# A two-layer graph network with a final graph convolution: edge fields computed ahead of a gather, a two-level index search, and a first stage in another order

### Which function is being tuned?

```python
N, D, E = 3125, 128, 100000        # nodes, features, edges; dst is sorted
for l in range(2):                 # attention layers on x
    out_self = x @ Ws[l] + bs[l]
    neigh = x[src] @ Wn[l] + bn[l]
    score = sigmoid(x[dst] @ Wa[l, :D] + neigh @ Wa[l, D:] + ba[l])
    agg, ssum = segment_sum(neigh * score, dst), segment_sum(score, dst)
    x = layer_norm(gelu(out_self + agg / (ssum + 1e-6)) + x, gamma[l], beta[l])
x = layernorm(x0 + x)              # x0 is the input
h = x @ kernel
out = layernorm(x + relu(segment_sum(edge_weight * h[dst], src) + bias))
```

### Which lines change?

The edge arrays are loaded once, 800 edges to a partition, and row, tile, target and two halves of the scaled weight are computed there, five 16-bit fields to an edge; this table of ten bytes an edge is written to HBM and the gathers read 128 edges from it, at an index in 32-bit words. The index search compares the first target of each partition with the pair numbers once, and one matmul a column brings, for each pair, the targets of the 25 blocks of its partition, which are compared and summed on VectorE. The first three columns have a semaphore of their own: they are transposed and copied first, and their groups counted, while the other columns arrive. What is left of the node products and of the edge transposes ("units") is placed behind single groups, with ScalarE copying all of it out; a bias is added by a second matmul with one row. The seven "self" products of layer 0 become pieces between the attention steps. All loads are issued on one queue, and the flag that admits the fast path is computed behind the thirteenth group.

```diff
+        fetched = [score_bufs[:, 128 + c * 4 * PW:128 + (c + 1) * 4 * PW] for c in range(NEAR)]
+        fetched += [nb2[:, c * 4 * PW:(c + 1) * 4 * PW] for c in range(COLS - NEAR)]
+        def fields(words, n, f, dt):
+            return words.bitcast(dt).rearrange("p (k h) -> p k h", h=HW)[:, 0:n, f]
+        FAR = COLS - NEAR
+        near_words, far_words = score_bufs[:, 128:128 + NEAR * 4 * PW], nb2[:, 0:FAR * 4 * PW]
+        k0 = 128 + NEAR * 4 * PW
+        key16 = score_bufs[:, k0:k0 + COLS * SLOTS // 2].bitcast(BF16).rearrange("p (c e) -> p c e", c=COLS)
+        def array_of(a, c):
+            if a == 1:
+                return key16[:, c, :]
+            return fields(fetched[c], SLOTS, ROW if a == 0 else PART + a - 2, BF16 if a == 0 else F16)
...
-        blocks = nc.dram_tensor("edge_blocks", [LASTB + 1, 3 * SLOTS], I32).ap()
+        blocks = nc.dram_tensor("edge_blocks", [NBLK, PW], F32).ap()
+        block_words = blocks.rearrange("b (w o) -> (b w) o", o=1)
...
+        HALVES = ((NEAR, NEAR + 8), (NEAR + 8, COLS))
+        FIRST_UNITS = [("wide", u, 0) for u in range(5)]
+        AFTER = {0: [("wide", 5, 0), ("wide", 6, 0)], 1: [("wide", 7, 0), ("wide", 8, 0)]}
+        AFTER.update({2 + k: [("logit", q, 0) for q in (2 * k, 2 * k + 1)] for k in range(3)})
+        AFTER[5] = [("logit", 6, 0), ("edges", 0, HALVES[0])]
+        AFTER[6] = [("edges", 0, HALVES[1]), ("edges", 1, HALVES[0])]
+        AFTER[7] = [("edges", 1, HALVES[1])]
+        AFTER.update({8 + 2 * j + h: [("edges", 2 + j, ((0, 8), (8, COLS))[h])] for j in range(2) for h in range(2)})
+        UNITS = FIRST_UNITS + [u for g in sorted(AFTER) for u in AFTER[g]]
...
-            sp.dma_start(samp_i, dst.rearrange("(p b e) -> p b e", b=T, e=BLOCK)).then_inc(samp_in, 16)
-            for f, a in enumerate((src, dst, edge_weight.bitcast(I32))):
-                over = bass.AP(a.tensor, 0, [[BLOCK, LASTB + 1], [1, SLOTS]])
-                sp.dma_start(blocks[:, f * SLOTS:(f + 1) * SLOTS], over).then_inc(blocks_out, 16)
+            by_k = "(p k) -> p k"
+            sp.dma_start(dst_e, dst.rearrange(by_k, k=K)).then_inc(dst_in, 16)
+            sp.dma_start(prev_e[1:P], dst[0:E - K].rearrange(by_k, k=K)).then_inc(dst_in, 16)
+            sp.dma_start(src_e, src.rearrange(by_k, k=K)).then_inc(src_in, 16)
+            sp.dma_start(wgt_e, edge_weight.rearrange(by_k, k=K)).then_inc(wgt_in, 16)
+            sp.dma_start(xs[:], x.rearrange(tiles, p=P)).then_inc(x_in_s, 16)
+            for l in range(L):
+                sp.dma_start(wideN[:, l, 0:D], Wn[l]).then_inc(w_in[l], 16)
+                sp.dma_start(wa2[:, l, :], Wa[l, D:2 * D].partition_broadcast(D)).then_inc(w_in[l], 16)
+                sp.dma_start(wa1[:, l:l + 1], Wa[l, 0:D].unsqueeze(1)).then_inc(w_in[l], 16)
+                sp.dma_start(biasN[:, l, 0:D], bn[l].partition_broadcast(P)).then_inc(w_in[l], 16)
+                sp.dma_start(ba_b[:, l:l + 1], ba[l:l + 1].partition_broadcast(P)).then_inc(w_in[l], 16)
+                sp.dma_start(wideS[:, l, :], Ws[l]).then_inc(w_in[l], 16)
+                sp.dma_start(biasS[:, l, :], bs[l].partition_broadcast(P)).then_inc(w_in[l], 16)
+                sp.dma_start(gam[:, l, :], gamma[l].partition_broadcast(P)).then_inc(w_in[l], 16)
+                sp.dma_start(bet[:, l, :], beta[l].partition_broadcast(P)).then_inc(w_in[l], 16)
+            sp.dma_start(kern[:], kernel1).then_inc(w_in[L - 1], 16)
+            sp.dma_start(bi1[:], bias1.unsqueeze(1)).then_inc(w_in[L - 1], 16)
...
-            pool.wait_ge(blocks_out, 48)
+            pool.wait_ge(blocks_out, 16)
             pool.wait_ge(bidx_ok, 1)
             for c in range(COLS):
-                pool.indirect_dma_start(fetched[:, c].rearrange("p f e -> p (f e)"), None, blocks,
-                                        bass.IndirectOffsetOnAxis(bidx[:, c:c + 1], 0)).then_inc(fetch_in, 16)
-            pool.wait_ge(half_ok, 1)
-            pool.wait_ge(prep_ok[2], 1)
-            nc.gpsimd.tensor_tensor(e_f[5], e_f[4], e_16[2], ALU.subtract).then_inc(rest_ok, 1)
-            pool.wait_ge(prep_ok[3], 1)
-            nc.gpsimd.tensor_tensor(e_f[5], e_f[5], e_16[3], ALU.subtract).then_inc(rest_ok, 1)
+                pool.indirect_dma_start(fetched[c], None, block_words,
+                                        bass.IndirectOffsetOnAxis(bidx[:, c:c + 1], 0)).then_inc(near_in if c < NEAR else far_in, 16)
+            pool.wait_ge(half_ok, 3)
...
+        def node_product(pe, to, t, weights, bias):
+            pe.matmul(to, xT[:, t * P:(t + 1) * P], weights, start=True, stop=False)
+            return pe.matmul(to, ones_row, bias, start=False, stop=True)
+        def unit(pe, i):
+            kind, q, l = ALL_UNITS[i]
+            b = i % 4
+            if i >= 4:
+                pe.wait_ge(un_sb, i - 3)
+            if kind == "wide":
+                for t in range(3 * q, min(T, 3 * q + 3)):
+                    last = node_product(pe, ps[0:P, b, (t % 3) * NW:(t % 3 + 1) * NW], t, wideN[:, l, :], biasN[0:1, l, :])
+            elif kind == "self":
+                for t in span(q):
+                    last = node_product(pe, ps[0:P, b, (t % PER_BANK) * D:(t % PER_BANK + 1) * D], t, wideS[:, l, :], biasS[0:1, l, :])
+            elif kind == "logit":
+                n = len(span(q)) * P
+                last = pe.matmul(ps[0:P, b, 0:n], wa1_rep[:, l, :], xT[:, q * PER_BANK * P:q * PER_BANK * P + n], start=True, stop=True)
+            elif kind == "last":
+                for t in span(q):
+                    last = pe.matmul(ps[0:P, b, (t % PER_BANK) * D:(t % PER_BANK + 1) * D], xT[:, t * P:(t + 1) * P], kern[:],
+                                     start=True, stop=True)
+            else:
+                c0, c1 = l
+                if q == 1:
+                    pe.wait_ge(key_ok, 2)
+                else:
+                    pe.wait_ge(near_in, 16 * NEAR)
+                    pe.wait_ge(far_in, 16 * FAR)
+                for c in range(c0, c1):
+                    last = edge_transpose(pe, b, c - c0, q, c)
+            last.then_inc(un_ps, 1)
+        def edge_transpose(pe, b, k, a, c):
+            return pe.transpose(ps[:, b, :].bitcast(BF16 if a < 2 else F16)[:, k * 128:k * 128 + P], array_of(a, c),
+                                ident16[0:P, 0:P] if a < 2 else identh[0:P, 0:P])
...
+            if kind == "self" and l == 0:
+                for m, k in enumerate(t):
+                    last = node_product(pe, ps[0:P, b, m * D:(m + 1) * D], k, wideS[:, 0, :], biasS[0:1, 0, :])
+                last.then_inc(pc_ps, 1)
+                return
...
+            pe.wait_ge(above_ok, 1)
+            for c in range(COLS):
+                last = pe.matmul(ps[0:P, 7, c * (T + 1):(c + 1) * (T + 1)], above[:, c * P:(c + 1) * P], rise, start=True, stop=True)
+            last.then_inc(rows_ps, 1)
...
+            features_turned(0)
+            pe.wait_ge(w_in[0], LOADS[0])
+            pe.wait_ge(wide_ok, 1)
+            pe.wait_ge(half_ok, 3)
+            for i in range(len(FIRST_UNITS)):
+                unit(pe, i)
             pe.wait_ge(bidx_ok, 1)
-            pe.matmul(ps[0:1, 7, 0:1], caught[:, 0:1], ones[:], start=True, stop=False)
-            pe.matmul(ps[0:1, 7, 0:1], caught[:, 1:2], ones[:], start=False, stop=True).then_inc(sum_ps, 1)
-            pe.wait_ge(et_sb, 8)
+            pe.wait_ge(near_in, 16 * NEAR)
+            for a in range(2):
+                if a == 1:
+                    pe.wait_ge(key_ok, 1)
+                for c in range(NEAR):
+                    last = edge_transpose(pe, (7, 4)[a], c, a, c)
+                last.then_inc(near_ps, 1)
             pe.sem_inc(A_bank, FREE_A)
             for G in range(READY[0]):
                 count_group(pe, G)
+                for u in AFTER.get(G, []):
+                    unit(pe, UNIT_NO[u])
+            pe.wait_ge(near_sb, 2)
+            pe.wait_ge(caught_ok, 2)
+            pe.wait_ge(weights_ok, 1)
+            for k in range(3):
+                last = pe.matmul(ps[0:1, 7, 0:1], caught[:, k:k + 1], ones[:], start=(k == 0), stop=(k == 2))
+            last.then_inc(sum_ps, 1)
 
             fast = is_fast(pe)
...
+        def copy_unit(act, i):
+            kind, q, l = ALL_UNITS[i]
+            b = i % 4
+            act.wait_ge(un_ps, i + 1)
+            if kind == "wide":
+                n = min(3, T - 3 * q)
+                nc.scalar.copy(NB[0][:, 3 * q:3 * q + n, :], ps[0:P, b, 0:n * NW].rearrange("p (t d) -> p t d", d=NW)).then_inc(un_sb, 1)
+            elif kind in ("self", "last"):
+                t = span(q)
+                nc.scalar.copy(so[:, t.start:t.stop, :], ps[0:P, b, 0:len(t) * D].rearrange("p (t d) -> p t d", d=D)).then_inc(un_sb, 1)
+            elif kind == "logit":
+                n = len(span(q)) * P
+                nc.scalar.activation(ab[:, q * PER_BANK * P:q * PER_BANK * P + n], ps[0:P, b, 0:n], ACT.Identity, bias=ba_b[:, l:l + 1]).then_inc(un_sb, 1)
+            else:
```

(152 more changed lines are left out.)

265 lines of the change are left out of this document (61 added, 204 removed).

### Where does the old version spend its time?

One profiled execution on the slowest core, in us unless ns is written; L12 is line 12 of the kernel. 1 busy time (PEld: TensorE's weight loads), 2 busy tenths in 40 slices (PEclk: granted clock), 3 DMA queues, 4 the chain that ended last, 5 costly groups with the idle time before them and its releaser, 6 DMA issues.

```text
span 923.8 us, 21391 instructions
## 1 busy us (share of the span) xinstructions
PE 746.3 (81%) x8760; PEld 632.7 (68%) x8760; DVE 764.7 (83%) x1128; ACT 565.4 (61%) x1008; POOL 65.4 (7%) x69
## 2 busy tenths in 40 slices
PE   6582347787777868999988987599999999999992
PEld 2381347777777867999978886577777777777761
DVE  6055699998999988767788778988999999999946
ACT  0105757666777766877797876566555555555544
POOL 0053000000001000000011001200000000000003
PEclk9676558998999989999999999599999999999996
DMA  6521000000000001000000000000000000000002
GB/s 189 148 76 33 1 1 1 1 2 1 1 1 2 2 1 35 23 15 2 1 1 1 2 1 1 2 2 1 2 2 1 0 0 0 0 0 1 2 1 72
DMA packets 23860, 14.57 MB, mean 16 GB/s; under 512 B 2436, under 2 KB 23138, under 8 KB 23783
## 3 DMA queue, kind: packets, MB, share of 16 engines
q1 hardware_dynamic: 15833, 8.40, 3.1%
q10 hardware_dynamic: 5870, 2.57, 1.0%
q0 software_dynamic: 2080, 2.51, 1.0%
HBM read 11.86 MB, written 6.40 MB: 20 GB/s over the span
## 4 chain that ended last, share of the span: by engine, by line
DVE 38%; PE 37%; ACT 8%; issue 7%; ACTq 4%; POOL 4%; DMA 1%; DVEq 0%; PEldq 0%; POOLq 0%
DVE hot L1016 18%; PE ps L625 13%; DVE score_bufs L1033 10%; PE ps L541 9%; PE ps L605 6%; PE ps L614 5%; ACTq L924 3%; DVE nb L1168 2%; POOL rstd L455 2%; ACT xs L817 2%; POOL arena L471 2%; ACT score_bufs L802 2%; DVE stats L1079 2%; DVE xa L1179 1%; ACT L802 1%
## 5 line engine op out<-in xcount | busy, mean ns | idle before, releaser
L541 PE MATMUL ps<-nb,score_bufs 125*125 125x129 f32 x2500 | 316.5, 282 | 69.2 <-DVE score_bufs L1033 67.9
L541 PEld LDWEIGHTS ps<-nb,score_bufs 125*125 125x125 f32 x2500 | 294.4, 192 | 86.2 <-DVE score_bufs L1033 72.1
L1016 DVE TENSOR_TENSOR hot<-edge_pairs,iota 128x3200 f16<-128x3200 bf16 (+1 forms) x252 | 318.9, 1311 | 21.7 <-PE ps L520 9.1
L1033 DVE TENSOR_TENSOR score_bufs<-score_bufs,arena 125x625 f32<-125x625 f32 x250 | 193.8, 803 | 44.1 <-ACT score_bufs L802 43.4
L802 ACT ACTIVATE score_bufs<-ab,nb 125x625 f32<-125x625 f32 x250 | 197.5, 818 | 45.2 <-PE ps L541 44.2
L625 PE MATMUL ps<-arena,hcur 125*128 125x500 f32 (+1 forms) x350 | 146.4, 545 | 0.2 <-ACT arena L862 0.2
L862 ACT COPY arena<-ps 125x500 f32<-125x500 f32 (+1 forms) x175 | 86.0, 537 | 82.6 <-PE ps L614 82.1
L788 ACT CAST arena<-ps 125x450 uint8<-125x450 f32 x189 | 84.8, 527 | 62.1 <-PE ps L520 62.1
L854 ACT ACTIVATE arena<-ps 125x450 f32<-125x450 f32 x189 | 89.8, 528 | 49.3 <-PE ps L605 48.9
L605 PEld LDWEIGHTS ps<-nb,hot 128*128 128x128 f16 x3150 | 93.9, 97 | 27.4 <-issue 17.0
L605 PE MATMUL ps<-nb,hot 128*128 128x50 f16 x3150 | 97.0, 186 | 17.5 <-DVE nb L1168 11.2
(11 more groups left out here) (120 smaller groups left out, 431.4 us busy)
## 6 DMA issues: line engine op xcount, KB each, us to landing
xs<-in_x_dram ACTq DMA_DIRECT2D x1, 1562.5 KB
edge_blocks<-in_src_dram SPq DMA_DIRECT2D x1, 1561.0 KB
edge_blocks<-in_dst_dram SPq DMA_DIRECT2D x1, 1561.0 KB
edge_blocks<-in_edge_weight_dram SPq DMA_DIRECT2D x1, 1561.0 KB
out_dram<-so SPq DMA_DIRECT2D x6, 250.0 KB
hot<-in_x_dram SPq DMA_DIRECT2D x1, 1250.0 KB
nb<-in_dst_dram SPq DMA_DIRECT2D x1, 390.6 KB
nb<-in_x_dram SPq DMA_DIRECT2D x1, 312.5 KB
```

The lines of the kernel that those rows point to most:

```text
L541: last = pe.matmul(ps[0:P, SUM_BANK[c] + k // 3, (k % 3) * (D + 1):(k % 3 + 1) * (D + 1)], SC[n % RING][:, k * P:(k + 1) * P], nbl[:, r, 0 ...
L1016: return nc.vector.tensor_tensor(to.rearrange("q w (v u) -> q w v u", u=2), at.rearrange("q (w u) -> q w u", u=2).unsqueeze(2).to_broadcas ...
L1033: nc.vector.tensor_tensor(SC[n % RING], SC[n % RING], C[:, r, j * JC:(j + 1) * JC], ALU.mult).then_inc(B_p, 1)
```

### What were the times without the change?

| what | value |
|---|---|
| time, median of 3 runs | 931.58 us (929.6 to 931.97) |
| the profiled execution's own time | 925.56 us |
| its span | 923.8 us |
| TensorE busy | 746.3 us (81%) |
| VectorE busy | 764.7 us (83%) |
| ScalarE busy | 565.4 us (61%) |
| GpSimd busy | 65.4 us (7%) |
| mean granted TensorE clock | 0.918 |
| moved in the first four fortieths of the span | 189, 148, 76, 33 GB/s |
| packets of the first hardware queue (8.40 MB) | 15,833 |
| each of the three edge_blocks copies | 1,561.0 KB |
| packets of the software queue, which carries the gathers (2.51 MB) | 2,080 |

### Faster or slower?

The edit cost 0.85% of the run time.

The change makes the kernel a little slower: 936.73 us median of 20 runs (930.54 to 942.39) against 928.15 us of 20 runs of the kernel before (925.22 to 931.97), a ratio of 1.0085 with a 95% interval of 1.0069 to 1.0102. The profiled execution took 939.86 us, with a span of 938.0 us; it is one of the longer ones, so single differences from its trace add up to 14 us, not to the 8.6 us of the medians.

What follows compares the result with a forecast made beforehand. The opening's chain before the first attention score (137.97 us) was taken as the limit, its count bound by VectorE; 64 − 10 − 4 − 2 − 6 = 42 us less than 931.6 gave 889.6, predicted 889 us, 8 in 10 between 873 and 905.

Steps and rivals of the forecast that it cites:

- the price of the bias matmuls: Opening, first node products: a bias matmul costs as much as the product's own, so 15 tiles take 9.4 us.
- the sum: Whole kernel: 64 − 10 − 4 − 2 − 6 = 42 us less, from 931.6 to 889.6 us.
- the time at which the node features x land: Opening loads: 3.2 MB at 189 GB/s take 17 us, so x lands near 20 us, not 35.09 us.
- the count of edges: After the first node products: counting takes 44 us for 34, the three engines staying coupled with two one-hot buffers.
- the flag behind it: Between the count and attention: the flag now comes after the count and costs 4 us.
- seven self products: First attention chunk: with bias they take some 11 us of TensorE, of which 6 us are charged.
- counting began: Opening: counting starts near 40 us, 64 us earlier than before.
- scores at 83.5 us: End of the opening: attention starts near 90 us, 48 us earlier than before.
- 2 us stand there: A term of 2 us subtracted from the gain, with no place in the kernel named for it.
- The fear that the gather's index in words would split its rows: Gathers: 520,000 packets instead of 2,080, an estimated 1,100 us, time near 2,000 us; a slower kernel had 0.04.

### Why was the prediction wrong?

I forecast 889 us, a gain of 42 us, and the kernel took 936.7 us, 0.85% more than before. What failed is the price of the bias matmuls in the sum and, behind it, the time at which the node features x land.

**The main cause is the form of the bias matmul.** Each tile of the node products of layer 0 gets its bias from a second matmul whose stationary operand is one row high, between matmuls of 128 rows. Making that operand 125 rows high, with ones in its first row and zeros below, and changing nothing else, took the kernel from 936.7 to 901.5 us: from slower than before to 3.2% faster, with the same number of instructions. I had charged a second matmul at the price of the first, 9.4 us for the first 15 tiles. They took 21.7 us, 0.361 us an instruction; with the full-height form they took 9.2 us. So the count of matmuls in the sum was right and their price was not: a price read from a run of equal shapes was carried over to alternating shapes.

**The same price stood twice more in the sum.** Ten more tiles stand in the count of edges that follows: I put 44 us on it and 4 on the flag behind it, and it took 51.5 us, with the full-height form 41.5. And seven self products move into the first attention chunk (from the table load ahead of the first score to the first sums); I put 11 us of TensorE on them and charged 6. They made TensorE the limit of a stretch that VectorE had set: from 138 to 200 us TensorE was busy for 59.8 of 62 us, the chunk grew from 62.6 to 82.9 us, and these 20 us were twice the 10 us by which scores began sooner. With the full-height form the chunk was 66.6 us, 4 us over before, about what I had charged; in a kernel that leaves the bias out it was 63.1 us, so where the products stand costs nearly nothing. In the profiled runs the full-height form gave back 12.9 us ahead of the count, 10.0 us in it and 16.3 us in the chunk. Not all of the last is the price of the self products: their 100 instructions at 0.205 in place of 0.112 us are an estimated 9 us. Most of the rest goes with the granted clock, which fell to 0.50 (1.2 GHz) behind four of the seven pieces while TensorE stayed busy, and the same 290 matmuls of the attention sums took 45.2 us in place of 38.8 (41.6 us in two other traces with the one-row form). The sum had no term for that.

**The second cause is the loads.** I took 189 GB/s from the first slice of the page before and had x land near 20 us. It landed at 44 us. That rate had belonged largely to three copies within HBM, which are gone (three times 1,561 KB, beside 1,562.5 KB of x); the new loads of edges and x, of 125 partitions (one of 124), moved 105 GB/s at a DMA share of 0.33. Issuing the edges on another queue left rate and share as they were (113 GB/s, 0.35; 931.5 us). Cutting each transfer into 112 and 13 partitions brought x by 17.2 us and the kernel to 913.3 us, with the one-row bias still in place. The Trainium skill's page "DMA: Bandwidth & Descriptors", section "Why a DMA increments its semaphore by 16 and not by 1", says that a transfer is spread over the largest number of engines up to 16 that divides the slowest dimension of both its sides, which for 125 is 5. The trace agrees: 5/16 is 0.31, the share was 0.33 to 0.35, and the cut lifted it to 1.11 (by a reading that is at least a tenth high there). The trace does not name the engines.

**What was right.** With the full-height bias and the cut loads together, counting began at 40.6 us (I had said near 40), scores at 83.5 us (near 90), and the kernel took 880.6 us; the plan of the change does what the sum said. (Of the sum's terms, 2 us stand there without a reason given.) The gathers left the chain of waits, and the arithmetic behind them with it. The fear that the gather's index in words would split its rows did not come true: the software queue carried 1,664 packets.

**What stays open.** What the form costs is shown, not what makes it. In the one-row form each weight load starts after a gap of 0.23 us and together with its matmuls; in the full-height form it runs ahead of them. The form costs at either level of the clock: at a granted clock of 0.50 (1.2 GHz) an instruction took 0.361 us in the one-row form and 0.217 us in the full-height form, at 1.00 (2.4 GHz) 0.205 and 0.112 us. In the kernel after the clock stood at 0.50 from 52 to 98 us, with TensorE busy for 22.5 of the first 24 us and for all of 80 to 95 us; with the full-height form it rose near 57 us, among these products. So of the 12.5 us that the first 15 tiles cost too much, an estimated 8.6 us are the form at the low level (60 instructions at 0.144 us) and the rest is the clock that did not rise. With the loads cut and the one-row bias the record shows 1.00 at a price of 0.361 us, but that record is wrong: 25 matmuls of the count took 1.22 us under it, as they do at 0.50 elsewhere, and then 0.80 us with the record unchanged. It is alternation that is dear, as far as is known, and not one row by itself: in the kernel before, 26 one-row matmuls in a row, of one column each, took 0.216 us each at 0.50, without a gap. At which height between 1 and 125 rows the gap goes was not run. From the first sums to the sums of the last attention chunk the kernel took 375.4 us where the kernel before took 373.0; with the full-height form it was 376.1, so these 2 to 3 us are not the bias's, and their cause is not shown.

### What carries over to other kernels?

Read a TensorE price from rows with the same sequence of shapes: a one-row matmul between full-height ones made both of them nearly twice as dear (0.205 us in place of 0.112 us in the first chunk), left or brought the granted clock down to 0.50 for the matmuls behind them, and zeros below the one row bought that back. Before a load is moved or merged, read its partition count and the DMA share of its stretch: here a share that stayed at a third while everything waited went with transfers of 125 partitions, and another queue did not mend it, while a cut into 112 and 13 did. Work that is moved into a later stage is paid there by whichever engine it makes the last one, so its price has to be checked against that engine's slack, not only against the slack of the engine that sets the stage now.

### What did the runs show of the hardware?

- Alternating float matmuls with 128 rows and with one row cost 0.361 us an instruction in the opening, at a granted clock of 0.50, and 0.205 us in the first chunk at 1.00; with 128 and 125 rows 0.217 us and, after the clock had risen, 0.112 us. The weight load itself was as long in either form, 0.49 us for two at 53 us (of one row and of 128 rows alike) and 0.55 us. The Trainium skill's page "TensorE: Matmul & The Clock Gate", section "Step-by-step: what each phase is for", says that a load's time goes by columns and not by rows, and that loads are, in either of two cases, pulled ahead of matmuls in flight; the loads' lengths agree with the first, and the second held here only where the heights were equal or nearly so.
- With the one-row form the granted clock stayed at 0.50 from 52 to 98 us with TensorE busy for all of 80 to 95 us, and it fell from 1.00 to 0.50 behind four of seven such pieces without a pause of the engine; with the full-height form it rose near 57 us and stayed at 1.00 behind the pieces.
- A recorded clock can be wrong: with the loads cut and the one-row bias, 1.00 was recorded while 25 matmuls went from 1.22 us (72 us) to 0.80 us (76 us).
- Transfers of 125 partitions moved about 105 GB/s on one queue and 113 GB/s on two; cut into 112 and 13 they moved 223 GB/s from 4 to 16 us.
- With the same loads on two queues x was ready at 42.5 us in one run and at 34.7 us in another, so the end of one load among several says little about it alone.
